# A mixture-of-experts graph kernel: expert tiles every 14 steps with four likely ones per pair, and their pieces set by hand into the last pair's layers

## The edit

- Expert tiles stand 14 steps apart instead of 16.5. From pair number 14 (the fifteenth) on, each pair's list has four tiles more than are certain to be full; before, only the last but one had them. A place for which no full tile is found is run on rows of the empty padding. By these rules 84 tiles have their beat before step 1609, where 80 did before step 1612.
- Three tiles get a hand-set beat for each of their pieces, between the layers of the last pair (`BETWEEN`). The rest follow 36 beats behind the last pair's start, 6 beats apart. The last pair's beats are no longer multiplied by 0.8.
- 103 tiles are issued without a condition instead of 102, and six places have one.
- The add of a tile's output comes 27 steps behind the tile's start instead of 23.
- In each pair, the second normalisation with its scale and shift is two fused VectorE operations for each tile instead of one for each tile and two over the pair, and it starts before the deviation is known. The window sums read their two column registers 4 steps ahead, and the last one is issued 1.5 steps earlier.
- The last two pairs' scatter and list beats are moved by a few beats.

```diff
@@ -24,12 +25,21 @@
 B_RING = 3
 FIRST_MOE = 76
 LATE_MOE = 62
-LAST_MOE = 44
-MOE_EVERY = 16.5
+AMONG = 36
+MOE_EVERY = 14
 TAIL_EVERY = 6
-LAST_PACE = 0.8
 MAYBE = 4
+MAYBE_FROM = 14
+SPARE = 2
 SCATTERED = 2
+
+
+Spots = namedtuple("Spots", "turn scale up0 gelu0 up1 gelu1 down0 down1 out add")
+EVEN = Spots(0, 1, 3, 5, 5, 7, 8, 11, 13, 27)
+TAIL = Spots(0, 1, 3, 5, 4.5, 6.5, 11, 12.5, 14, 15)
+BETWEEN = (Spots(1, 1.5, 6, 8.5, 12.5, 13.5, 18.2, 18.4, 26.5, 27.5),
+           Spots(12.7, 14, 18.6, 20.5, 18.8, 22.5, 29.2, 29.4, 33, 34),
+           Spots(26.5, 27.5, 29.6, 31.5, 35.5, 36.2, 37, 38.5, 40.5, 41.5))
 
 
 class Chain:
...
@@ -87,22 +97,29 @@
         done = [p[-1] + 1 for p in self.pairs]
         self.upto = [max(0, (ROUTED * n * P - experts * (P - 1)) // P) for n in done]
         final = self.MOE - self.upto[-2]
-        self.upto[-2] += MAYBE
+        self.upto = [n + MAYBE if q >= MAYBE_FROM else n for q, n in enumerate(self.upto)]
         self.upto[-1] = self.upto[-2] + final
         self.NS = self.NQ - SCATTERED
         self.sorted_upto = [0] + [p[-1] + 1 for p in self.pairs[:self.NS]]
         self.SLOTS = self.upto[-1]
-        self.SURE = self.SLOTS - 3 - MAYBE
+        self.SURE = self.SLOTS - MAYBE - SPARE
         self.new = [b - a for a, b in zip([0] + self.upto, self.upto)]
-        self.pair_of, self.moe_beat, self.tail = [], [], []
+        self.pair_of, self.spots = [], []
+        last = self.beat[-1]
+        between = list(BETWEEN)
+        at = 0
         for q in range(self.NQ):
             for k in range(self.new[q]):
-                at = self.beat[q] + (LAST_MOE if q == self.NQ - 1 else FIRST_MOE if q < self.NS else LATE_MOE)
-                if self.moe_beat:
-                    at = max(at, self.moe_beat[-1] + (TAIL_EVERY if self.moe_beat[-1] >= self.ET else MOE_EVERY if k else 12))
+                at = max(at + MOE_EVERY, self.beat[q] + (FIRST_MOE if q < self.NS else LATE_MOE))
                 self.pair_of.append(q)
-                self.moe_beat.append(at)
-                self.tail.append(at >= self.ET)
+                if at < self.ET - 3 and between:
+                    self.spots.append(Spots(*(at + s for s in EVEN)))
+                elif between:
+                    self.spots.append(Spots(*(last + s for s in between.pop(0))))
+                    after = last + AMONG
+                else:
+                    self.spots.append(Spots(*(after + s for s in TAIL)))
+                    after += TAIL_EVERY
 
 
 def gnn_moe(nc, x, src_cols, dst_cols, next_dst_cols, weight_cols, epsilon,
...
@@ -362,8 +378,8 @@
                 sp.wait_ge(s_appended, 16 * E * plan.sorted_upto[min(q, NS - 1) + 1])
                 for n in range(NS, q + 1):
                     sp.wait_ge(s_sent[n % 2], 16 * ROUTED * len(plan.pairs[n]))
-                if q >= NQ - 2:
-                    sp.wait_ge(s_pad_rows, 16 if q == NQ - 2 else 16 * (E + 1))
+                if q >= MAYBE_FROM:
+                    sp.wait_ge(s_pad_rows, 16 if q < NQ - 1 else 16 * (E + 1))
                 if j >= X_RING:
                     sp.wait_ge(s_added, 16 * (j - X_RING + 1))
                 at = sp.value_load(row_list[0:1, j:j + 1], min_val=0, max_val=E * CAP)
...
@@ -431,34 +448,33 @@
 
             def pair(q):
                 at, m = plan.beat[q], len(plan.pairs[q])
-                pace = LAST_PACE if q == NQ - 1 else 1
-                yield at + pace * 1
+                yield at + 1
                 act.wait_ge(s_h0t, q + 1)
                 nc.scalar.copy(h0t[:, 0:m * D], node[0][:, 0:m * D]).then_inc(s_h0c, 1)
-                yield at + pace * 8
+                yield at + 8
                 deviation(q, 0, m)
                 for half in range(2):
-                    yield at + pace * (12 + half)
+                    yield at + (12 + half)
                     act.wait_ge(s_z1t, 2 * q + half + 1)
...
@@ -500,13 +516,13 @@
                 ins.then_inc(s_ge, 1)
 
             def tile_work(j):
-                at = plan.moe_beat[j]
-                yield at + 1
+                at = plan.spots[j]
+                yield at.scale
                 act.wait_ge(s_list, plan.pair_of[j] + 1)
                 scale_rows(j)
-                yield at + 5
+                yield at.gelu0
                 gelu(j, 0)
-                yield at + 6.5 if plan.tail[j] else at + 7
+                yield at.gelu1
                 gelu(j, 1)
 
             weave([pair(q) for q in range(NQ)] + [tile_work(j) for j in range(plan.SURE)], lambda n: None, ET)
...
@@ -554,7 +570,7 @@
                 for i in range(m):
                     for c in range(ROUTED):
                         if q < NQ - 1 or i + c == 0:
-                            yield at + (48 if q < NQ - 1 else 31) + 2 * i + c
+                            yield at + (48 if q < NQ - 1 else 36.5) + 2 * i + c
                         if i == 0 and c == 0:
                             pool.wait_ge(s_slot, q + 1)
                             pool.wait_ge(s_rows2, q - NS + 1)
...
@@ -572,7 +588,7 @@
                                         compute_op=ALU.add).then_inc(s_added, 16)
 
             def tile_out(j):
-                yield plan.moe_beat[j] + (15 if plan.tail[j] else 23)
+                yield plan.spots[j].add
                 add_outputs(j)
 
             weave([pair(q) for q in range(NS, NQ)] + [tile_out(j) for j in range(plan.SURE)], step, ET)
...
@@ -725,20 +740,20 @@
                     ins.then_inc(s_f2, 1)
 
             def tile_work(j):
-                at, tail = plan.moe_beat[j], plan.tail[j]
-                yield at
+                at = plan.spots[j]
+                yield at.turn
                 if j == 0:
                     pe.wait_ge(s_w2, 16 * E)
                 turn_rows(j)
-                yield at + 3
+                yield at.up0
                 up(j, 0)
-                yield at + 4.5 if tail else at + 5
+                yield at.up1
                 up(j, 1)
-                yield at + 11 if tail else at + 8
+                yield at.down0
                 pe.wait_ge(s_list, plan.pair_of[j] + 1)
                 e = pe.value_load(expert_list[0:1, j:j + 1], min_val=0, max_val=E - 1)
                 down(j, 0, e)
-                yield at + 12.5 if tail else at + 11
+                yield at.down1
                 down(j, 1, e)
 
             weave([pair(q) for q in range(NQ)] + [tile_work(j) for j in range(plan.SURE)], step, ET)
...
@@ -872,9 +887,10 @@
 
             def window_sums():
                 for i in range(W):
-                    yield edge_steps(i) + 1
+                    yield edge_steps(i) - 3
                     lo = dve.value_load(cols[0:1, i:i + 1], min_val=0, max_val=(AGG - 1) * D)
                     hi = dve.value_load(cols[0:1, W + i:W + i + 1], min_val=0, max_val=(AGG - 1) * D)
+                    yield edge_steps(i) + (1 if i < W - 1 else -0.5)
                     t = plan.needs[i]
                     if t >= AGG:
                         dve.wait_ge(s_base[((t + 1) % AGG) // 2], 16 * ((t + 1) // AGG))
...
@@ -917,34 +932,40 @@
...
                 moments_of(sec)
-                yield at + pace * 21
-                chain(normalise(sec, sec, 1))
-                chain(dve.tensor_tensor(per_pair(second[:, wide], m), per_pair(second[:, wide], m), over_tiles(g2_row, m), ALU.mult))
-                chain(dve.tensor_tensor(per_pair(second[:, wide], m), per_pair(second[:, wide], m), over_tiles(beta2_row, m), ALU.add))
-                yield at + pace * 22
+                yield at + 21
+                dve.wait_ge(s_var, 4 * q + 2)
+                for i in range(m):
+                    ins = dve.scalar_tensor_tensor(out=sec[i], in0=sec[i], scalar=n_moments[:, 2 * i:2 * i + 1], in1=g2_row, op0=ALU.subtract, op1=ALU.mult)
+                chain(ins)
+                dve.wait_ge(s_dev, 4 * q + 2)
+                chain(dve.reciprocal(n_rstd[:, 0:m], n_rstd[:, 0:m]))
+                for i in range(m):
+                    ins = dve.scalar_tensor_tensor(out=sec[i], in0=sec[i], scalar=n_rstd[:, i:i + 1], in1=beta2_row, op0=ALU.mult, op1=ALU.add)
+                chain(ins)
+                yield at + 22
...
@@ -1028,7 +1049,7 @@
                 last = q == NQ - 1
                 if last:
                     dve.tensor_copy(ends[:, :], running[:, :]).then_inc(s_ends, 1)
-                yield at + pace * 39
+                yield at + 36.5 if q == NQ - 2 else at + 39
                 new = plan.new[q]
                 if new == 0:
                     dve.sem_inc(s_list, 1)
...
```

More of the change, by code:

```diff
@@ L1 @@
+from collections import namedtuple
 from contextlib import ExitStack
@@ L152, in gnn_moe @@
         views = []
-        for width in (P, P, 2 * P, P, 1, 1, W, W, E, E, E * E, E, SLOTS - plan.upto[-2]):
+        for width in (P, P, 2 * P, P, 1, 1, W, W, E, E, E * E, E, max(plan.new)):
             views.append(const[:, at:at + width])
@@ L325, in pair @@
                 if t + AGG < NT:
```

(55 more changed lines are left out.)

## The computation

```python
def gnn(v, edge_weight, epsilon, w1, b1, g1, beta1, w2, b2, g2, beta2, src, dst):   # 6250 nodes of 256 values
    msgs = v[src] * edge_weight[:, None]                                            # 206250 edges, sorted by dst
    agg = segment_sum(msgs, dst, num_segments=v.shape[0])
    h = agg + epsilon * v
    h = relu(layer_norm(h @ w1.T + b1, g1, beta1))                                  # 256 -> 512
    return relu(layer_norm(h @ w2.T + b2, g2, beta2))                               # 512 -> 256

def experts(xt, Wr, br, ln_g, ln_b, W1, b1, W2, b2):                                # 8 experts, two for each node
    probs = softmax(xt @ Wr + br)
    top_p, top_idx = top_k(probs, 2)
    weights = top_p / top_p.sum(axis=-1, keepdims=True)
    xn = normalise(xt)
    xe = xn[None] * ln_g[:, None, :] + ln_b[:, None, :]
    h = gelu(einsum('end,edh->enh', xe, W1) + b1[:, None, :])                       # 256 -> 1024
    y = einsum('enh,ehd->end', h, W2) + b2[:, None, :]                              # 1024 -> 256
    return (weights[:, :, None] * picked(y, top_idx)).sum(axis=1)

x = x + gnn(layernorm(x), edge_weight, ...)
x = x + experts(layernorm(x), ...)
```

## Where the time went without the edit

| measure | before |
| --- | --- |
| time, median of 3 | 2512.64 us (2508.82 to 2519.21) |
| the profiled execution: its time, its span | 2511.95 us, 2510.1 us |
| granted TensorE clock, mean of the span | 0.912 of full speed |
| TensorE matmul busy | 2011.9 us (80%) |
| VectorE busy | 1293.6 us (52%) |
| ScalarE busy | 648.2 us (26%) |
| GpSimd busy | 1721.2 us (69%) |
| gathers (L546): issued, mean of one | 1612, 960 ns |
| adds into `out` (L571): issued, mean of one | 103, 1599 ns |
| last step's matmul (L615) starts at | 2269.3 us |

### One profiled run, no edit

One profiled execution on the slowest core, in us unless ns is written; L12 is line 12 of the kernel. 1 busy time (PEld: TensorE's weight loads), 2 busy tenths in 40 slices (PEclk: granted clock), 3 DMA queues, 4 the chain that ended last, 5 costly groups with the idle time before them and its releaser, 6 DMA issues.

```text
span 2510.1 us, 40921 instructions
## 1 busy us (share of the span) xinstructions
PE 2011.9 (80%) x9926; PEld 1610.5 (64%) x9926; DVE 1293.6 (52%) x4836; ACT 648.2 (26%) x1573; POOL 1721.2 (69%) x1728
## 2 busy tenths in 40 slices
PE   0677768788888878878888878888778888887896
PEld 0344436577676767767667767777667677766785
DVE  6355455466455556636556636636636645654211
ACT  4101002122223222313222322322312222223342
POOL 1777777777777777777777777777777777771211
PEclk9778879899899999989899989999989999998898
DMA  9954555666666666675666676666665666664563
GB/s 307 314 157 127 156 163 145 194 183 194 208 198 196 200 195 191 195 217 161 206 201 187 193 216 175 194 207 192 200 204 157 198 204 190 203 198 126 175 190 84
DMA packets 225484, 476.88 MB, mean 190 GB/s; under 512 B 42336, under 2 KB 140256, under 8 KB 219488
## 3 DMA queue, kind: packets, MB, share of 16 engines
q0 software_dynamic: 92592, 225.96, 33.6%
q1 hardware_dynamic: 131504, 247.16, 30.3%
q10 hardware_dynamic: 1152, 1.07, 0.1%
HBM read 426.62 MB, written 95.33 MB: 208 GB/s over the span
## 4 chain that ended last, share of the span: by engine, by line
PE 33%; SPq 22%; DMA 15%; issue 11%; POOL 9%; DVE 8%; ACT 1%; ACTq 1%; DVEq 0%; POOLq 0%
PE window L615 10%; POOL gathered L546 9%; PE up L712 9%; SPq L358 7%; DMA expert_queues<-sorted_rows 6%; PE down_bank L723 6%; SPq L356 5%; SPq L357 5%; DMA gathered<-normed_nodes,src_sb 4%; PE node L658 3%; DMA sorted_rows<-rows 3%; DMA x_in<-expert_queues 2%; PE node L692 2%; DVE select L852 1%; DVE n_stats L902 1%
## 5 line engine op out<-in xcount | busy, mean ns | idle before, releaser
L546 POOL DMA_INDIRECT gathered<-normed_nodes,src_sb x1612 | 1548.2, 960 | 544.3 <-issue 509.0
L615 PE MATMUL window<-gathered,select 128*128 128x256 f32 x3224 | 984.0, 425 | 304.3 <-DMA gathered<-normed_nodes,src_sb 274.8
L615 PEld LDWEIGHTS window<-gathered,select 128*128 128x128 f32 x3224 | 613.4, 209 | 554.1 <-issue 316.6
L852 DVE TENSOR_SCALAR select<-const,rel_sb,wgt_sb 128x128 f32<-128x128 f32 x1612 | 533.4, 366 | 831.5 <-PE window L615 799.0
L712 PEld LDWEIGHTS up<-xt,w_now 128*128 128x128 f32 x3296 | 412.1, 199 | 36.6 <-ACT xt L487 26.9
L712 PE MATMUL up<-xt,w_now 128*128 128x128 f32 x3296 | 416.9, 283 | 16.2 <-ACT xt L487 16.2
L723 PE MATMUL down_bank<-w_all,hid_t 128*128 x1648 | 421.2, 402 | 2.7 <-issue 1.5
L723 PEld LDWEIGHTS down_bank<-w_all,hid_t 128*128 128x128 f32 x1648 | 327.6, 202 | 60.3 <-issue 14.1
L498 ACT ACTIVATE hid_t<-up,small 128x128 f32<-128x128 f32 x824 | 235.5, 369 | 332.1 <-PE up L712 314.1
L571 POOL DMA_INDIRECT out<-y_sb,goes_to x103 | 164.7, 1599 | 212.9 <-DVE y_sb L1088 193.1
L487 ACT ACTIVATE xt<-xt_bank,small 128x128 f32<-128x128 f32 x206 | 83.2, 454 | 496.4 <-issue 438.7
(11 more groups left out here) (162 smaller groups left out, 1308.8 us busy)
## 6 DMA issues: line engine op xcount, KB each, us to landing
w_now<-expert_w SPq DMA_DIRECT2D x103, 1024.0 KB, 6.0
expert_queues<-sorted_rows SPq DMA_DIRECT2D x360, 130.0 KB
gathered<-normed_nodes,src_sb POOLq DMA_INDIRECT x1612, 3.1
x_in<-expert_queues SPq DMA_DIRECT2D x103, 130.0 KB, 4.3
bias<-expert_b SPq DMA_DIRECT2D x103, 128.0 KB, 5.7
sorted_rows<-rows SPq DMA_DIRECT2D x45, 260.0 KB, 3.2
w_all<-expert_w SPq DMA_DIRECT2D x8, 1024.0 KB, 17.6
w_all<-x SPq DMA_DIRECT2D x7, 896.0 KB, 11.7
```

Source lines behind the costliest of these rows:

```text
L546: pool.indirect_dma_start(gathered[:, n % RING, :], None, x_scratch, bass.IndirectOffsetOnAxis(ap=src_sb[:, n:n + 1], axis=0)).then_inc(s_ ...
L615: nc.tensor.matmul(window[i % 2][:, 0:D], select[:, n % SELS, :], gathered[:, n % RING, :], start=(n % WINDOW == 0), stop=(n + 1 == edge_s ...
L852: dve.tensor_scalar(select[:, n % SELS, :], iota, rel_sb[:, n:n + 1], wgt_sb[:, n:n + 1], ALU.is_equal, ALU.mult).then_inc(s_select, 1)
```

## Timing with the edit

New time over old: 1.0073, so slower.

The changed kernel takes 2527.9 us (median of 7 runs, 2521.45 to 2539.03) against 2512.64 us (7 runs by now, 2503.58 to 2519.21): slower by less than 1%, ratio 1.0073 with a 95% interval of 1.005 to 1.0097. The profiled execution took 2535.7 us, its span is 2533.9 us (before: 2511.95 and 2510.1), and its mean granted TensorE clock is 0.898 (before 0.912).

What follows compares the result with a forecast made beforehand. GpSimd was taken to bound the kernel up to the last gather and TensorE behind the last step. Terms -22, -12, -7, +8 and -5 gave -38 us, 2475 us; a third of an empty place made it 2479, range 2460 to 2500.

Steps and rivals of the forecast that it cites:

- GpSimd sets the pace in the steps: Up to the last gather: GpSimd needs 1.26 us a step, waited only 23.2 us in 2169 us; TensorE close behind.
- TensorE's share of four more tiles fits its idle time: In front of the last step: only GpSimd's adds for the four tiles, 1.60 + 0.30 us each, cost time, +8 us.
- The later add wins back 5 us: In the steps: adding a tile's output later recovers part of GpSimd's 23.2 us of waits for outputs, -5 us.
- Three tiles fewer behind the last pair: Row of tiles behind the last pair: three tiles of 7.48 us each leave it, -22 us.
- the conditional tile becomes an ordinary one: At the end: the 14.1 us between the last two outputs shrinks to an ordinary tile's 7.5, -7 us.
- The last pair's stretch falls from 64 to 52 us: Last pair's own stretch: three tiles in its holes and fewer VectorE operations shorten it, -12 us.
- A third of an empty place: Unsure places finding no full tile: each sends a tile to the conditional end, +14.1 us; a third of one counted.
- The way to end not faster: In the steps at 14: TensorE outruns the ring's slack, GpSimd waits, 2512 us; chances 0.07 same, 0.03 slower.

Runs made afterwards that it cites:

- the rows in time: Changed kernel with each pair's first tile at 84 steps instead of 76 and row loads issued 22 steps ahead instead of 6: 2459.65 us, ratio 0.9793.

## Looking back

### Why the prediction was wrong

The forecast was 2479 us, between 2460 and 2500; measured were 2527.9. The main cause is the loading of the expert tiles' rows. In the changed kernel TensorE stops 26 times, 195.2 us in all, for rows whose load stands in the program of SyncE, the engine that issues it, behind the sixteen appends (the copies of a pair's sorted rows into the expert queues); the ring of gathered rows does not hold these stops, GpSimd waits, and the last gather starts 46.9 us later. With only the row loads issued 22 steps ahead of the tile instead of 6, the kernel took 2488.9 us and the last gather started at 2262.5 us, as before the change. With a pair's first tile moved from 76 to 84 steps behind the pair as well, it took 2459.65 us.

The stops are of two kinds. Seventeen of the 26, 136.2 us, are at a pair's first tile, whose load has to wait until that pair's own appends have landed; an earlier place in the program does not help it, and in the kernel before they were there already, 77.5 us in 20 stops. They grew by the later add: with the add alone put back, 28.1 us are left. The other nine, 59.0 us where there was 1.1, are at tiles whose rows were written at least 56 us earlier and whose load is only behind in the program. They came with the four more tiles in a pair's list: without these, at 14 steps, there is none, and with the loads issued early 11.5 us are left. (At 16.5 steps a pair's fourth tile is caught as well, and there are 22 such stops, 119.7 us. The kernel before has that spacing too and only 1.1 us of them; why is open.) The prediction has no term for either kind, though the trace of the kernel before had the first, 78.7 us of waits for `x_in` in all, and the chain of its page spends more on SyncE's commands than on GpSimd:

```profile
PE 33%; SPq 22%; DMA 15%; issue 11%; POOL 9%; DVE 8%; ACT 1%; ACTq 1%; DVEq 0%; POOLq 0%
```

How such a stop looks: TensorE's timeline of the changed kernel, the turning of two tiles' rows (start, us, what, and in brackets the idle time ahead of it with its releaser), the second a pair's first tile:

```profile
978.40 0.38 PE L715 MATMUL xt_bank<-const,x_in 128*128 128x128 f32 x2
978.62 1.03 PE L631 MATMUL window<-gathered,select 128*128 128x256 f32 x4
...
1031.19 0.69 PE L715 MATMUL xt_bank<-const,x_in 128*128 128x128 f32 x2 [10.80 <-DMA x_in<-expert_queues]
1031.68 2.77 PE L631 MATMUL window<-gathered,select 128*128 128x256 f32 x6
```

and SyncE's DMA queue at the same time, from the middle of that pair's appends (`expert_queues<-sorted_rows`) to the load:

```profile
1008.44 0.36 SPq L402 DMA_DIRECT2D bias<-expert_b  x1
1010.19 6.76 SPq L374 DMA_DIRECT2D expert_queues<-sorted_rows  x4
1017.05 0.52 SPq L340 DMA_DIRECT2D x_tile<-x  x1
1018.37 0.39 SPq L394 DMA_DIRECT2D w_now<-expert_w  x1
1020.15 4.44 SPq L374 DMA_DIRECT2D expert_queues<-sorted_rows  x3
1024.63 0.58 SPq L346 DMA_DIRECT2D agg<-own_terms  x1
1029.09 0.35 SPq L386 DMA_DIRECT2D x_in<-expert_queues  x1
```

The appends follow each other at about 2 us where the plan has 1.25 steps for one, 1.25 x 1.4 = 1.7 us, and whatever stands behind them in the program is late by the sum. Sixteen took 36.4 us here from the first to the last, 1.92 us for one where nothing stands between two, most of it two register loads and the 0.54 us of the DMA command; in their middle SyncE waits for the eighth, which landed 2.7 us after its issue. The last landed 4.3 us after its issue, and only then, at 1029.09 us, did the load of the first tile go out. The Trainium skill, "DMA: Bandwidth & Descriptors", section "Issuing engines are not separate DMA queues", says that issuing from several engines saves only the sequencer's time, usually small beside the transfer. Here it is not small: 1.92 us of SyncE's program for an append, against 4.3 us from issue to landing for the last one, and sixteen in a row. Whether another engine issuing them would be faster was not tried.

Point by point:

- *GpSimd sets the pace in the steps, and TensorE's share of four more tiles fits its idle time: +8 us.* This step failed: +46.9 us, with the stops for late rows, 195.2 us in all, that the sum leaves out. The work does fit. With the rows in time the same density, four more tiles in front, ran the 64-step stretches in 88 to 89 us for the most part, with the last gather at 2246.9 us, 16 us earlier than before. What the idle share hid is that TensorE runs its program in order: a single late tile stops the window sums as well. Idle time is an average; the question was where it lay when a row load came late.
- *The later add wins back 5 us.* Wrong in sign. The wait for outputs fell only from 23.2 to 17.7 us, and with the add alone put back to 23 steps the kernel took 2512.67 us, 15 us less, and the waits for rows fell from 195.2 to 68.0 us. A likely reading, not shown: GpSimd's in-order wait for an output held the gathers, and with them TensorE's arrival at the tile whose rows were still on their way. For the pair whose stop is printed above, TensorE is ready for the first tile at 1020.4 us in the changed kernel and at 1023.1 with the add put back, so 2.7 us later, but the pair's last append also goes out 7.4 us earlier (1016.6 against 1024.0), which fits the fewer stops ahead of it. Once the rows came in time the later add did no harm: GpSimd waited 1.2 us for outputs in all, 22 us less than before the change.
- *Three tiles fewer behind the last pair, -22 us, and the conditional tile becomes an ordinary one, -7 us.* Right, taken together: from the first product of the first regular tile to that of the last tile it was 143.4 us for nineteen tiles and is 115.2 for sixteen, -28.2 us, and from there to the end 25.5 and 25.3 us. A tile still takes 7.47 us, where the conditional one stood 13.5 us behind its neighbour.
- *The last pair's stretch falls from 64 to 52 us.* Wrong: it fell only to 61.1. In it, with three tiles placed by hand, TensorE is busy for 40.20 of 61 us and its granted clock is 0.78 (before 43.71 of 64 and 0.85). A reading, not tested: the layers' chain from TensorE to VectorE to ScalarE and back is no shorter for having other work in its holes. Ahead of it, the last pair also begins 22.3 us behind the last gather instead of 14.5, as TensorE is further behind: its last window matmul starts 15.5 us behind that gather instead of 6.1.
- *A third of an empty place: +5 us.* There was none: 103 adds into `out`, as before.
- *The way to end not faster: TensorE without idle time falls further behind than the ring holds, 2512 us.* The ring did overflow, and the loss was larger than that rival had it. But its reason was wrong: density by itself is not enough. The kernel before with only the spacing at 14 steps took 2518.36 us, 0.25% more; the changed kernel with the spacing back at 16.5 took 2522.44 us and was still slower than before.

What the stops cost does not go by their sum. The gather of step 1055, where the lists begin to hold four tiles more, came at 1482.7 us before and at 1496.7 in the changed kernel, with 96.0 us of waits for rows ahead of it. It came at 1483.5 us with the spacing back at 16.5 steps and 104.9 us of waits, and at 1482.7 with 14 steps, the loads early and 75.6 us of waits. So neither the waits nor the 14 steps alone make the 14 us. The kernels differ in how many of these stops are longer than 9 us: seven in the changed kernel, one and two in the others. That the ring carries the shorter ones is a likely reading, not shown. The other 33 us are lost behind step 1055. There the tiles follow each other every 14 steps without a gap, and so slide through the beats in which the appends hold SyncE's program; in a kernel without these extra tiles that stretch took 789.8 us instead of 813.4, and with the row loads moved 779.8.

The waits feed on themselves. The kernel before with the first tile five steps earlier took 2811.34 us: each stop stands among the layers of the next pair and delays its sort and appends, which carry the next rows; 64 steps then took 103.0 to 106.1 us instead of 88.8 to 91.3. The changed kernel with its second normalisation put back shows the onset: at four pairs in a row the stop at the first tile is 0.5 to 1.1 us, at the next 3.4, and at the five behind it 9.5 to 11.3, though each of these tiles stands 76 steps behind its pair. The loop is read from these times; no run broke it at another place.

The clock adds to it. After the 10.80 us stop, the six window matmuls took 2.77 us, 0.46 each, where four took 1.03 us, 0.26 each, at 978.62; the granted clock is 0.50 from 1031.2 to 1034.2 us and 1.00 from 978 to 980. Over 1480 to 2260 us the granted clock is 0.92 in the changed kernel, 0.93 before and 0.95 with the rows in time. The levels are 1.2 and 2.4 GHz. The Trainium skill, "TensorE: Matmul & The Clock Gate", section "What's actually happening", says that the throttled state is the default and that activity releases it; the trace agrees, with the granted clock at 0.50 right behind the stop.

### What to carry to other kernels

Before packing more work on an engine with idle time, look up for each of its pieces what it waits for, and when that is issued in the program of the engine that issues it: a load six steps ahead is late if sixteen copies of 2 us of program each stand in front of it. A load whose data is ready early should be issued well ahead of the busy stretch of its engine's program; here that edit was worth 39 us. A load whose data comes late wants the work behind it moved back; with the first tile moved too it was 68 us. Where a stop delays the very work that produces the next input, a few us of slack decide between nothing and a new pace.

### What was not expected of the hardware

Nothing in the chip itself was new, but two sizes were. Five steps (7 us) less between a pair's appends and its first tile made the kernel 12% slower. And two fused VectorE operations for each tile, in place of separate ones, were worth about 16 us (2543.64 against 2527.9) over 25 pairs, which would be 0.6 us for each pair if it came evenly; where in the time they were saved stays open, since the profiled execution of the kernel without them does not show it.
